# A gated delta rule on one core: the chunk stage with keys and queries transposed once, squares on ScalarE and fewer stores

## The diff under test

- Keys are projected with their heads in another order, and are transposed by products with the identity into two halves of the partitions, so that keys and queries of a chunk lie in the array's operand layout at once; the per-chunk copies of ScalarE go, and the key products take their operands in place, eight per chunk with 64 by 32 weights instead of four with 128 by 64.
- ScalarE squares keys and queries; VectorE only sums. The routing products run ahead of the key projections, and the routing on VectorE ahead of the norms.
- The chunk loop is written out. The exponential has four buffers, the masked products and the first attention product two each, and the two stored results are written for two chunks together, one store each.
- The total decays are computed after the loop, and their products on VectorE stand between the two halves of the inverses.
- The norm weight multiplies the rows of the output weights, once, on ScalarE; GpSimd's ten multiplications of the gates go.
- Keys, values and gates are stored by head with one transfer a tile (eight, four and four before); the gates are read back ahead of the recurrence's first loads; keys and values are read in four transfers instead of one.

```diff
 # TensorE
+            def route(t):
+                for k in range(KC):
+                    m = nc.tensor.matmul(psum[:, 3, t * 20:(t + 1) * 20], hT[:, k, t * 128:(t + 1) * 128], wsm[:, k, :],
+                                         start=(k == 0), stop=(k == KC - 1), skip_group_check=True)
+                m.then_inc(S["sm_mm"], 1)
...
                 for hp in range(4):
-                    m = nc.tensor.transpose(psum[:, 5 + m_ % 2, hp * 128:(hp + 1) * 128], kq[:, q, t, hp * 128:(hp + 1) * 128], ident[:, :])
+                    if q:
+                        m = nc.tensor.transpose(psum[:, 5 + m_ % 2, hp * 128:(hp + 1) * 128], ht[:, t, hp * 128:(hp + 1) * 128], ident[:, :])
+                    for h2 in range(0 if q else 2):
+                        at_ = (2 * (hp % 2) + h2) * 128 + hp // 2 * 64
+                        m = nc.tensor.matmul(psum[64 * h2:64 * h2 + 64, 5 + m_ % 2, hp * 128:(hp + 1) * 128], kq[:, 0, t, at_:at_ + 64], ident[:, :],
+                                             start=True, stop=True, skip_group_check=True, tile_position=(0, 64 * h2))
...
+            def system(c):
+                pe.wait_ge(S["rg_ok"], c + 1)
+                if c >= 2:
+                    pe.wait_ge(S["e_ok"], c - 1)
+                nc.tensor.matmul(psum[:, c % 2, 0:256], f["gt"], rg[c % 2].rearrange("p g i -> p (g i)"), start=True, stop=True,
+                                 skip_group_check=True).then_inc(S["d_mm"], 1)
+
+                pe.wait_ge(S["kqT_ok"], TT + c // 4 + 1)
+                if c >= 2:
+                    pe.wait_ge(S["kk_rd"], c - 1)
+                for hp in range(4):
+                    hh, s_ = hp // 2, hp % 2
+                    for h2 in range(2):
+                        part, at_ = slice(64 * h2, 64 * h2 + 64), 64 * s_ + 32 * h2
+                        m = nc.tensor.matmul(psum[at_:at_ + 32, (2, 4)[c % 2], hh * 64:hh * 64 + 64], kqT[part, 1, c, hp, :], kqT[part, :, c, hp, :],
+                                             start=True, stop=True, skip_group_check=True, tile_position=(64 * h2, at_))
+                m.then_inc(S["kk_mm"], 1)
...
-            for t in range(NT - 2):
-                project(0, t)
+            for t in range(NT - 1):
+                route(t)
             hidden_T(NT - 1)
+            project(0, 0, "wk")
             pe.wait_ge(S["ln_hT"], NT + NT)
-            for t in range(NT - 2, TT):
-                project(0, t)
+            route(NT - 1)
+            for t in range(1, TT):
+                project(t, t, "wk")
             pe.wait_ge(S["wq_in"], 16)
             for t in range(TT):
-                project(1, t)
-                if t:
-                    transpose_tile(0, t - 1)
-            transpose_tile(0, TT - 1)
+                project(TT + t, t, "wq")
+                transpose_tile(0, t)
 # ScalarE
+                nc.scalar.activation(sq[t % 2], tile, ACT.Square).then_inc(S["sq_ok"], 1)
...
+            nc.scalar.activation(f["wo"], f["wo"], ACT.Copy, scale=f["onorm"]).then_inc(S["wo_ok"], 1)
...
-            with act.Fori(0, NC // 2) as i:
-                for q in range(2):
-
-                    act.wait_ge(S["kk_mm"], i * 2 + (q + 1))
-                    stage_kq(i, q)
 # GpSimd
-                nc.gpsimd.tensor_tensor(gate_t, gate_t, f["onorm"][:, None, None, :].to_broadcast([128, KC, 2, DK]), ALU.mult)\
-                    .then_inc(S["gn_ok"], 1)
 # VectorE
+            def system(c):
+
+                masked(c)
+                if c:
+                    attention(c - 1)
+                if c + 1 < NC:
+                    weighted_decay(c + 1)
+                if c >= 4:
+                    v.wait_ge(S[f"lt_st{c // 2 % 2}"], 16 * (c // 4))
+                v.wait_ge(S["eb_ok"], c + 1)
+                v.wait_ge(S["kk_rd"], c + 1)
+                nc.vector.tensor_tensor(four(of_chunk(lt2, c)), four(ex[c % 4]), kkm[c % 2][:, :, 1, :][:, :, None, :].to_broadcast([128, 2, X, C]),
+                                        ALU.mult).then_inc(S["lt_ok"], 1)
+                nc.vector.tensor_tensor(four(at1[c % 2]), four(ex[c % 4]), kkm[c % 2][:, :, 0, :][:, :, None, :].to_broadcast([128, 2, X, C]),
+                                        ALU.mult).then_inc(S["at1_ok"], 1)
...
+            for c in range(NC):
+                system(c)
+            attention(NC - 1)
+            inverses(0)
+            v.wait_ge(S["dec_ok"], 5)
+            st.did(nc.vector.tensor_tensor(bDC, bDC, gw[:, :, 8:16], ALU.mult))
+            nc.vector.tensor_tensor(wGam, wGam, gw[:, :, 16:24], ALU.mult).then_inc(S["wgam_ok"], 1)
+            inverses(1)
 # SyncE, the stores of the loop
+            for p in range(NC // 2):
+                q = p % 2
+                sp.wait_ge(S["lt_ok"], 2 * p + 2)
+                sp.dma_start(L_dram[p * 64:(p + 1) * 64, :].rearrange("(g h) (j i) -> (h j) g i", h=4, j=C),
+                             lt2[q].rearrange("p (g i) -> p g i", g=2 * SG)).then_inc(S[f"lt_st{q}"], 16)
+                if p % 2 == 1 and p >= 3:
+                    four_in((p - 3) // 2)
+                sp.wait_ge(S["at_ok"], 2 * p + 2)
+                sp.dma_start(A_dram[:, 2 * p:2 * p + 2, :].rearrange("p c n -> p (c n)"), at2[q]).then_inc(S[f"at_st{q}"], 16)
```

More of the change, by code:

```diff
@@ L280, in _, with heads, by_head @@
                 sp.dma_start(proj[name], io[name].rearrange("(k p) n -> p k n", p=128)).then_inc(S["wvg_in"], 16)
[L282 to L293, removed]
+            def heads(tile):
+                return tile.rearrange("p (h n) -> p h n", h=4)
+            def by_head(dram, t):
+                return dram[:, t * 128:(t + 1) * 128, :].rearrange("h p n -> p h n")
             sp.wait_ge(S["gw_ok"], 12)
@@ L327, in _ @@
[L327 to L334, removed]
-            for t in range(TT):
[L336 to L344, removed]
+            def four_in(n):
+                hf, g = n // QG, n % QG
+                for q in range(2):
+                    sp.wait_ge(S[f"lt_st{q}"], 16 * (n + 1))
+                sp.dma_start(systems[hf][:, g].rearrange("p n i -> p (n i)"), L_dram[n * 128:(n + 1) * 128, :]).then_inc(S[f"l_in{hf}"], 16)
@@ L346, in inverses_out @@
+            four_in(2 * QG - 1)
             def inverses_out(hf):
@@ L365, in load_keys_values @@
             def load_keys_values(g, q):
-                sp.dma_start(kvg[q].rearrange("p c n -> p (c n)"),
-                             KV_dram[:, bass.ds(g * 2, 2), :].rearrange("p c n -> p (c n)")).then_inc(S[f"kv_in{q}"], 16)
+                for h in range(4):
+                    sp.dma_start(kvg[q][32 * h:32 * h + 32], KV_dram[h, bass.ds(g * 64, 64), :].rearrange("(c i) n -> i c n", c=2))\
+                        .then_inc(S[f"kv_in{q}"], 16)
             def load_attention(g, q):
@@ L373, in load_attention @@
                         .then_inc(S[f"a_in{q}"], 16)
+            for t in range(TT):
+                sp.wait_ge(S["z_ok"], 2 * TT + 2 * t + 1)
+                sp.dma_start(by_head(KV_dram[:, :, 128:256], t), heads(dbuf[:, (t % 2) * D:(t % 2 + 1) * D])).then_inc(S[f"v_st{t % 2}"], 16)
+                sp.wait_ge(S["z_ok"], 2 * TT + 2 * t + 2)
+                sp.dma_start(by_head(G_dram, t), gate[:, :, t * 128:(t + 1) * 128]).then_inc(S["g_st"], 16)
+            inverses_out(0)
+            sp.wait_ge(S["g_st"], 16 * TT)
+            for h in range(4):
+                sp.dma_start(gate_h[32 * h:32 * h + 32], G_dram[h].rearrange("(c i) n -> i c n", c=NC)).then_inc(S["g_in"], 16)
+            sp.wait_ge(S["kt_st"], 16 * TT)
+            for q in range(2):
+                sp.wait_ge(S[f"v_st{q}"], 16 * TT // 2)
+                sp.wait_ge(S[f"at_st{q}"], 16 * NC // 4)
+            sp.wait_ge(S["zeros"], 1)
             for q in range(2):
@@ L573, in silu, with roots @@
                 act.wait_ge(S["z_mm"], m_ + 1)
-                nc.scalar.activation(kq[:, q, t, :], psum[:, (0, 1, 2, 4)[m_ % 4], :], ACT.Silu).then_inc(S["z_ok"], 1)
+                tile = ht[:, t, :] if q else kq[:, 0, t, :]
+                nc.scalar.activation(tile, psum[:, RING[m_ % 4], :], ACT.Silu).then_inc(S["z_ok"], 1)
+                if m_ >= 2:
+                    act.wait_ge(S["sq_rd"], m_ - 1)
+                act.wait_ge(S["z_ok"], m_ + 1)
+                nc.scalar.activation(sq[t % 2], tile, ACT.Square).then_inc(S["sq_ok"], 1)
+            def roots(q):
+                act.wait_ge(S["ln_mv"], 2 * NT + q + 1)
+                nc.scalar.activation(norms[:, q], norms[:, q], ACT.Sqrt).then_inc(S["ln_std"], 1)
             def transposed(q, t):
@@ L578, in transposed @@
                 act.wait_ge(S["kqT_mm"], m_ + 1)
-                if q == 0:
-                    act.wait_ge(S[f"kt_st{t % 2}"], 16 * 8 * (t // 2 + 1))
-                nc.scalar.activation(kqT[:, q, 4 * t:4 * t + 4], psum[:, 5 + m_ % 2, :].rearrange("p (h c i) -> p c h i", h=4, c=4),
+                if q and t == 0:
+                    act.wait_ge(S["kt_st"], 16 * TT)
```

(132 more changed lines are left out.)

244 lines of the change are left out of this document (70 added, 174 removed).

## What the kernel has to compute

```python
# x: (1250, 512) -> layernorm -> graph layer (gather, two products, segment sum, GRU) -> x
# x = x + ffn(layernorm(x)), H = 8 heads, DK = DV = 64, E = 4 experts, top 2 of them per token
rw, sel = top_k(softmax(h @ Wgate), 2);  w_full = rw / sum(rw) put at sel;  m = w_full > 0
q, k = l2norm(silu(h @ Wq)), l2norm(silu(h @ Wk))      # by head
v, beta = silu(h @ Wv), sigmoid(h @ Wb)
g = -exp(A_log) * softplus(h @ Wa + dt_bias)           # beta and g are zero where m is zero
def step(S, x):                                        # S: E x H x DK x DV, token after token
    S = S * exp(gt)
    delta = (vt - kt @ S) * bt
    S = S + outer(kt, delta)
    return S, (qt * DK ** -0.5) @ S
core = sum over experts of w_full * o
core = core * rsqrt(mean(core * core) + 1e-5) * o_norm_weight * silu(h @ Wg)
return core @ Wo
```

## Baseline

| what | value |
|---|---|
| time, median of 3 runs | 1360.27 us (1358.86 to 1365.13) |
| profiled execution, its own time | 1365.12 us |
| its span in the trace | 1363.3 us |
| TensorE busy (matmul) | 1172.5 us, 86% |
| VectorE busy | 866.5 us, 64% |
| ScalarE busy | 500.1 us, 37% |
| GpSimd busy | 528.3 us, 39% |

### Profiler output for the unedited kernel

How to read it: one execution, slowest core, us unless ns; L and a number is a source line. 1 busy time by engine, 2 the same in 40 slices (tenths; PEclk the granted TensorE clock), 3 DMA queues, 4 the chain that set the end, 5 groups by cost and what they waited for, 6 DMA issues and landing times. The chain is left out here.

```text
span 1363.3 us, 25957 instructions
## 1 busy us (share of the span) xinstructions
PE 1172.5 (86%) x7702; PEld 542.1 (40%) x7702; DVE 866.5 (64%) x1580; ACT 500.1 (37%) x1131; POOL 528.3 (39%) x666
## 2 busy tenths in 40 slices
PE   6899999999999869999999997577991068999978
PEld 3323333333333324444444554344440035555544
DVE  4465666666656500554544566588999957888876
ACT  1144455555545401122221334556110035555531
POOL 1277777777777500000000000354121046676720
PEclk9899999999999979999999998877896579999989
DMA  5477888878888541200000314277215253443401
GB/s 187 145 255 256 258 273 259 256 255 275 260 257 268 166 185 45 79 0 0 1 0 0 124 35 72 62 177 177 78 39 162 46 179 72 84 78 72 83 15 68
DMA packets 212730, 180.70 MB, mean 133 GB/s; under 512 B 158031, under 2 KB 173647, under 8 KB 212530
## 3 DMA queue, kind: packets, MB, share of 16 engines
q1 hardware_dynamic: 185490, 92.99, 24.5%
q0 software_dynamic: 25920, 84.96, 20.2%
q10 hardware_dynamic: 1248, 1.91, 0.4%
HBM read 150.54 MB, written 29.27 MB: 132 GB/s over the span
## 5 line engine op out<-in xcount | busy, mean ns | idle before, releaser
L422 POOL DMA_INDIRECT arena<-P_scratch,arena x324 | 308.8, 953 | 112.1 <-issue 82.5
L748 PE MATMUL psum<-arena 128*128 128x512 f32 x648 | 307.7, 615 | 21.6 <-DVE arena L1109 15.5
L1109 DVE TENSOR_TENSOR arena<-psum,arena 128x512 f32<-128x512 f32 x324 | 215.3, 687 | 94.6 <-PE psum L748 46.8
L521 ACT ACTIVATE arena<-arena 128x512 f32<-128x512 f32 x324 | 201.6, 630 | 196.9 <-DVE arena L1109 194.0
L748 PEld LDWEIGHTS psum<-arena 128*128 128x128 f32 x648 | 114.0, 190 | 217.9 <-DVE arena L1109 115.5
L428 POOL MEMSET accT<- 128x512 f32 x1 | 0.5, 525 | 295.1 <-DVE xt L1179 295.1
L931 PE MATMUL psum<-accT,arena 64*32 64x256 f32 x1280 | 55.3, 396 | 68.4 <-DVEq L1341 67.3
L817 PE MATMUL psum<-arena 128*128 128x512 f32 x240 | 108.0, 593 | 0.6 <-ACT arena L540 0.6
L822 PE MATMUL psum<-arena,hT 128*128 128x512 f32 x240 | 107.9, 592 | 0.0
L455 POOL TENSOR_TENSOR arena<-accT,arena 128x512 f32<-128x512 f32 x79 | 82.3, 1042 | 41.1 <-issue 35.4
L761 PE MATMUL psum<-arena 128*32 128x512 f32 x648 | 87.6, 613 | 3.9 <-ACT arena L521 3.9
(11 more groups left out here) (208 smaller groups left out, 1683.2 us busy)
## 6 DMA issues: line engine op xcount, KB each, us to landing
arena<-ea_T SPq DMA_DIRECT2D x27, 768.0 KB, 5.9
arena<-P_scratch,arena POOLq DMA_INDIRECT x324, 3.8
L_scratch<-arena SPq DMA_DIRECT2D x40, 128.0 KB, 2.3
A_scratch<-arena SPq DMA_DIRECT2D x40, 128.0 KB, 1.7
arena<-KV_scratch SPq DMA_DIRECT2D x20, 256.0 KB, 2.7
accT<-X_scratch SPq DMA_DIRECT2D x80, 64.0 KB, 2.0
accT<-A_scratch SPq DMA_DIRECT2D x80, 64.0 KB, 2.1
arena<-wih_T SPq DMA_DIRECT2D x1, 3072.0 KB
```

The source lines that it names most:

```text
L422: nc.gpsimd.indirect_dma_start(pg[:, k % PGN, :], None, P_dram, bass.IndirectOffsetOnAxis(ap=srci[:, k:k + 1], axis=0)).then_inc(landed[k ...
L521: nc.scalar.activation(rl[:, k % RLN, :], pg[:, k % PGN, :], ACT.Relu).then_inc(S["relu_ok"], 1)
L748: nc.tensor.matmul(psum[:, k % RB, :], ea[:, k // LAST % 2, (k % LAST) * TP:(k % LAST + 1) * TP], a["w1e"], start=True, stop=True).then_in ...
L1109: nc.vector.tensor_tensor(pg[:, slot, :], psum[:, k % RB, :], pg[:, slot, :], ALU.add)\
```

## A guess before measuring

No engine full in the loop, VectorE nearest its limit; behind the loop VectorE alone sets the pace. Terms minus 12, 10, 2, plus 1, plus 12, minus 7, minus 4 sum to minus 22: 1338 us, range 1318 to 1354.

## Measured

Run time went down by 1.6%.

| what | before | after |
|---|---|---|
| time, median of 4 runs | 1362.3 us (1358.86 to 1365.13) | 1340.12 us (1338.46 to 1342.51) |
| ratio | 1 | 0.984, 95% interval 0.9807 to 0.9872 |
| profiled execution, its own time | 1365.12 us | 1338.46 us |
| its span in the trace | 1363.3 us | 1336.5 us |
| VectorE busy | 866.5 us | 838.4 us |

The change makes the kernel faster by 22 us in the medians.

The account below looks back on a forecast made before the run.

Parts of the forecast that it names:

- Gates: First half of the inverses: GpSimd's ten multiplications each hold up one VectorE operation by about 1 us; removing them gives minus 10 us.
- The wait for the attention stores ahead of the inverses: Between the chunk loop and the inverses: VectorE's wait for the attention stores goes, minus 2 us.
- The two products between the halves: Inverses: two small VectorE operations come in between, plus 1 us.
- The loop: Chunk loop, 40 chunks: more buffers, fewer stores and no ScalarE copies take it from 99 to about 87 us, minus 12.
- 9.3 us for the exponential: Chunk loop: VectorE's waits for the exponential, taken as short handoffs, 9.3 us of its 22 us of gaps.
- 10.2 us that were put down to the store of a system: Chunk loop: VectorE's waits for the store of a system, taken as short handoffs, 10.2 us.
- closed gaps: Chunk loop: most of VectorE's 22 us of gaps should close, while its multiply by the write strengths stays at 653 and 614 ns.
- The start: Ahead of the chunk loop: plus 12 us for later projections and key transposes, minus 7 us for decays and key-store waits.
- later projections and dearer key transposes: Ahead of the loop: key projections wait for the last token tile, eight products replace four transposes per key tile; plus 12 us.
- decays and store waits: Between projections and loop, 22 us: the decays and waits for key stores go, minus 7 us.
- Gate loads ahead of the recurrence: Recurrence: gates loaded ahead of it, minus 4 us.
- The way to slower: Chunk loop: doubled key products make TensorE at lower clock the limit; loop stays 99 us, start loses 12, time about 1362 us.

## Afterwards

### Why the forecast of 1338 us was right, and which of its terms were not

The forecast was 22 us faster, and the medians show 22 us. The main causes of the outcome are three. The ten multiplications of the gates by the norm weight left GpSimd: made alone, this took 9.7 us off the kernel before (ratio 0.9929). The chunk loop up to the inverses takes 80.0 instead of 91.5 us in the traces; with its handoffs, stores and copies undone together it takes 85.5 us. And the loop starts 3.7 us earlier, 3.1 us of it by the change. That these add up to the forecast is in part luck: its terms for the loop and for the gate loads were too large, and its term for the start missed by 8.7 us the other way, 0.6 us of which lie ahead of the change.

Gates. The forecast said that each of GpSimd's ten products held up one VectorE operation of the inverses by about 1 us, minus 10 us. In the traces the first half of the inverses proper falls from 73.5 to 63.6 us. With the gates' products alone taken off GpSimd it took 63.8 us. Mechanism and size were right. The Trainium skill, on the page "SBUF — State Buffer", section "SBUF: two separate sides", says that VectorE and GpSimd share one pair of ports as an exclusive lock, which also binds a VectorE operation with two SBUF inputs against a GpSimd operation that reads SBUF; the trace agrees: 2.34 us beside GpSimd's product, 1.39 us without.

The wait for the attention stores ahead of the inverses: minus 2 us forecast, 2.2 us in the trace before, 0.1 us after. The two products between the halves: plus 1 us forecast, 1.0 us measured.

The loop. The forecast took the stretch from 856.5 to 955.5 us as 99 us for 40 chunks and put it at 87 us, minus 12. That reading failed: VectorE's first product of the loop starts at 866.61 us, so 10 us of the 99 are start, and the loop proper takes 89.3 us, 79.9 us after. The "9.3 us for the exponential" was called one of many short handoffs; it is a single wait, the one ahead of the first chunk. Of the 10.2 us that were put down to the store of a system, 7.8 us were that wait. So the gain in the loop is 9.4 us, or 11.5 us with the wait ahead of the inverses. Its cause is only in part what the forecast named: ScalarE's copies, put back alone, cost 0.3 us in the loop; the old buffers and order of waits, put back alone, 3.1 us; one store for each chunk instead of two chunks, put back alone, 3.8 us; 3.8 us of the 11.5 us were not told apart.

The forecast also expected the gain from closed gaps, with VectorE's multiply by the write strengths staying at 653 and 614 ns. It fell to 507 ns, and VectorE's busy time in the loop up to the inverses from 76.39 to 71.83 us; of its 15.1 us of idle time there, 7.0 us closed. With the old buffers and order of waits put back alone the multiply took 621 ns and VectorE was busy for 75.83 us, while its idle time did not grow (7.3 against 8.1 us). So what this part of the change gave came from shorter VectorE operations. The fewer stores gave closed gaps: with one store a chunk VectorE was idle for 12.3 us and busy for 71.50 us. Which of the edited waits shortens the multiply, and whether it is GpSimd's products beside it that lengthen it, was not tested.

The start. The forecast had plus 12 us for later projections and dearer key transposes, minus 7 us for decays and store waits, so plus 5. The first part was about right: the transposes behind the last query projection start 13.6 us later. First the kernel before, then the kernel after:

```profile
834.03 1.04 PE L854 MATMUL psum<-ident,arena 128*128 128x128 f32 x8
```

```profile
847.64 1.09 PE L821 MATMUL psum<-ident,arena 128*64 128x128 f32 x16
```

The second part was mis-sized: from there to VectorE's first product the kernel before takes 32.6 us, the kernel after 15.2 us, 17.4 us less instead of 7. What was missing is GpSimd's first product, which began 7 us after its release by TensorE because its configuration step stood behind the wait. One small product of GpSimd put into its idle time of the kernel before takes 6.7 us off the time (ratio 0.9951), and the loop starts 6.6 us sooner after the release; GpSimd's code written out without it takes nothing off (ratio 1.0001). The kernel after has the step at 464 us and pays nothing. The other 10.8 us were read from the two traces only. The decays took 4.8 us of them, between 851.6 and 856.4 us. Another 4.1 us lie between the start of those transposes and the first normalisation of the queries (8.3 us before, 4.2 us after), where ScalarE of the kernel before waits for a key store. The last 1.9 us were not told apart. The wait, in the kernel before:

```profile
839.47 0.60 ACT L582 ACTIVATE arena<-psum 128x512 f32<-128x512 f32 x1 [3.21 <-DMA KV_scratch<-arena]
```

Gate loads ahead of the recurrence: minus 4 us forecast, 2.5 us in the traces for the whole recurrence. No run isolated them, and no gain of theirs is shown. From the start of the second half of the inverses to the end, the kernel before took 331.7 us in its trace (1031.59 to 1363.3 us), but only 326.2 us (1034.90 to 1361.1 us) in the trace with GpSimd's loop written out, whose code behind the loop is the same; the kernel after took 329.1 us, and the kernels after with parts of the loop undone 326.3 to 329.1 us. The two rows at which the second half starts, kernel before and kernel before with GpSimd's loop written out:

```profile
1031.59 0.19 DVE L1327 MEMSET ht<- 128x160 f32 x1
```

```profile
1034.90 0.19 DVE L1327 MEMSET ht<- 128x160 f32 x1
```

So the terms that were too large (loop by 2.6 us, gate loads by at least 1.5 us) made up for about half of the 8.7 us by which the start was mis-sized. The profiled pair lies at 26.8 us and the medians at 22 us; 2.5 us of the pair's distance are this recurrence and 0.6 us lie ahead of the change.

The way to slower, in which the doubled key products at TensorE's lower clock would bind the loop, did not come. At full clock (granted clock 1.00, the upper of the two levels, in both stretches) the products of a chunk take as long as before; kernel before, then kernel after, in the timeline:

```profile
878.81 0.45 PE L898 MATMUL psum<-arena,accT 128*64 128x64 f32 x8
```

```profile
877.08 0.43 PE L839 MATMUL psum<-arena 64*32 64x64 f32 x16
```

The lower clock came less often: the mean granted clock of the loop was 0.94, against 0.82 before. Where it was 0.80, in the kernel with handoffs, stores and copies undone together, the loop with the doubled products still took 85.5 us and not 91.5 us, with VectorE busy for 76.28 us of it and TensorE for 65.11 us.

### What to carry to other kernels

Before a stage is divided by its number of steps, find the first operation in it on the engine that sets its pace: a single wait at the start looks like a handoff of every step in a sum over the stage. An operation on GpSimd that is off the path can still lie on it through VectorE's operations beside it, so it is priced by how much longer those are than their equals. Where the first product of GpSimd stands behind a wait, look at when its configuration step is issued; a small product placed earlier in GpSimd's work moves it into idle time.

### What the runs showed of the hardware

GpSimd's first elementwise product after the gathers starts 6.9 us (856.9 to 863.84 us) or 7.2 us (859.3 to 866.56 us) after the configuration step that its sequencer issues for it, with nothing shown as busy in between; later products start without the gap, also where the step is issued again (40 times in the kernel before). Where the step was issued before a wait (464.0 and 465.2 us), the product started at once when the wait ended. The Trainium skill, on the page "GPSIMD Engine Reference", section "Instruction dispatch", gives about 6 us for the first call of a freshly loaded GpSimd routine after such a step; the trace shows the same kind of gap, about 1 us longer, for a plain product. That it is the loading of code is not shown by any run here.

The trace has two records for each of the key products. Sixteen records with 64x32 weights and 64 columns, placed on different parts of the array, took 0.43 us together, and eight with 128x64 weights and the same columns 0.45 us: here the number of instructions did not set the time. The transposition of a tile of keys took 1.09 us in sixteen records of products with the identity, where four transposes of 128x128 of the queries end in 0.63 us; which of the differences between the two makes it dearer was not tested.
